# Summing a state-space scan over its states by accumulating transposes instead of identity matmuls

## What was changed

The matmul of identity by state becomes a transpose of each 128-token block of the state, accumulated in PSUM, so that y arrives with tokens on partitions and channels along the free axis. The same holds for the skip term. The z projection swaps its operands, so that silu(z) has tokens on partitions too. The y store writes two DMAs of 512-byte pieces in place of one. In the second phase the gated product has tokens on partitions, and so TensorE transposes it (16 blocks a chunk), ScalarE copies the blocks to `yT`, and `project` reads that; these parts are mixed with the experts of the chunk before.

```diff
--- before.py
+++ after.py
@@ -309,8 +309,9 @@
                     u, m = divmod(g, CT)
                     b, c, d = unit_of(u)
                     sp.wait_ge(y_taken, g + 1)
-                    sp.dma_start(y_dram[d][2 * c:2 * c + 2, :, m * T:(m + 1) * T].rearrange("h p n -> p h n"),
-                                 ys[:, g % 2, :].rearrange("p (h n) -> p h n", h=2)).then_inc(y_stored[g % 2], 16)
+                    for h in (0, 1):
+                        sp.dma_start(y_dram[d][2 * c + h].rearrange("p (t e) -> p t e", e=DI)[:, :, m * P:(m + 1) * P],
+                                     ys[:, g % 2, half(h)].rearrange("p (t e) -> p t e", e=P)).then_inc(y_stored[g % 2], 16)
 
                 def load_c(u, j, s):
 
@@ -383,8 +384,8 @@
 
                 steps(unit)
                 store_y(GROUPS - 1)
-                sp.wait_ge(y_stored[0], 16 * (GROUPS // 2))
-                sp.wait_ge(y_stored[1], 16 * (GROUPS // 2))
+                sp.wait_ge(y_stored[0], 32 * (GROUPS // 2))
+                sp.wait_ge(y_stored[1], 32 * (GROUPS // 2))
                 sp.wait_ge(sz_stored, 16 * NCH)
 
             @block.tensor
@@ -409,9 +410,11 @@
                         claim(key)
                         freed(pe, ("turn", q, 0))
                         freed(pe, ("turn", q, 1))
-                    at = (0 if kind == "xi" else DI) + m * P
                     for k in which:
-                        last = nc.tensor.matmul(bank(key)[:, :], w_in[:, k, at:at + P], xnT[:, k, :], start=(k == 0), stop=(k == KC - 1))
+                        if kind == "xi":
+                            last = nc.tensor.matmul(bank(key)[:, :], w_in[:, k, m * P:(m + 1) * P], xnT[:, k, :], start=(k == 0), stop=(k == KC - 1))
+                        else:
+                            last = nc.tensor.matmul(bank(key)[:, :], xnT[:, k, m * P:(m + 1) * P], w_in[:, k, DI:2 * DI], start=(k == 0), stop=(k == KC - 1))
                     if which[-1] == KC - 1:
                         last.then_inc(bank_full[PLACE[key] % 2], 1)
 
@@ -481,15 +484,17 @@
                     pe.wait_ge(hc_ready, r + 1)
                     if n == 0:
                         wait(pe, y_taken, g)
-                    for h in (0, 1):
-                        last = nc.tensor.matmul(y_ps[:, half(h)], ident[:, :], state[:, r % RING, half(h)], start=(n == 0), stop=(n == NS - 1))
+                    for k in range(TC // P):
+                        last = nc.tensor.matmul(y_ps[:, k * P:(k + 1) * P], state[:, r % RING, k * P:(k + 1) * P], ident[:, :], is_transpose=True,
+                                                start=(n == 0 and k % TT == 0), stop=(n == NS - 1), skip_group_check=True)
                     last.then_inc(reduced, 1)
 
                 def add_skip(g):
 
                     pe.wait_ge(skip_made, g + 1)
-                    for h in (0, 1):
-                        nc.tensor.matmul(y_ps[:, half(h)], ident[:, :], ys[:, g % 2, half(h)], start=False, stop=False, skip_group_check=True)
+                    for k in range(TC // P):
+                        nc.tensor.matmul(y_ps[:, k * P:(k + 1) * P], ys[:, g % 2, k * P:(k + 1) * P], ident[:, :], is_transpose=True,
+                                         start=False, stop=False, skip_group_check=True)
 
                 def pieces(u, j):
                     v, q, g = later(u), front_of(u), CT * u + j // NS
@@ -688,7 +693,7 @@
 
                     u, m = divmod(g, CT)
                     act.wait_ge(xc_done, u + 1)
-                    wait(act, y_stored[g % 2], 16 * (g // 2))
+                    wait(act, y_stored[g % 2], 32 * (g // 2))
                     nc.scalar.activation(ys[:, g % 2, :], xc[:, u % 2, m, :], ACT.Copy, scale=skip[:, unit_of(u)[2], m:m + 1]).then_inc(skip_made, 1)
 
                 def make_decay(s):
@@ -1058,6 +1063,7 @@
         yf = sb("yf", [P, 2, CT, T])
         yb = sb("yb", [P, 2, CT, T])
         sz = sb("sz2", [P, 2, CT, T])
+        yT = sb("yT", [P, TT, CT, P])
         xr = sb("xr", [P, 2, TT, DM])
         v = sb("v", [P, 2, TT, DM])
         result = sb("result", [P, 2, TT, DM])
@@ -1086,6 +1092,8 @@
         in_loaded = [sem(f"in2_loaded{k}") for k in (0, 1)]
         summed = sem("summed")
         gated = sem("gated")
+        turned = sem("turned2")
+        yT_taken = sem("yT_taken")
         proj_ready = sem("proj_ready")
         v_ready = sem("v_ready")
         stat_ready = [sem(f"stat_ready{k}") for k in (0, 1)]
@@ -1193,16 +1201,26 @@
 
         @block.tensor
         def _(pe):
-            def project(c, slot):
-
-                pe.wait_ge(gated, c + 1)
-                wait(pe, v_ready, 2 * c)
-                for t in range(TT):
-                    for k in range(CT):
-                        last = nc.tensor.matmul(pO[t // 2][:, (t % 2) * DM:(t % 2 + 1) * DM], yf[:, slot, k, t * P:(t + 1) * P], w_out[:, k, :],
-                                                start=(k == 0), stop=(k == CT - 1))
-                    if t % 2:
-                        last.then_inc(proj_ready, 1)
+            def turn(c, slot, t):
+
+                if t == 0:
+                    pe.wait_ge(gated, c + 1)
+                if t > 1:
+                    pe.wait_ge(yT_taken, TT * c + t - 1)
+                for k in range(CT):
+                    last = nc.tensor.transpose(pT[t % 2][:, k * P:(k + 1) * P], yf[:, slot, t, k * P:(k + 1) * P], ident[:, :])
+                last.then_inc(turned, 1)
+
+            def project(c, slot, t):
+
+                if t == 0:
+                    wait(pe, v_ready, 2 * c)
+                pe.wait_ge(yT_taken, TT * c + t + 1)
+                for k in range(CT):
+                    last = nc.tensor.matmul(pO[t // 2][:, (t % 2) * DM:(t % 2 + 1) * DM], yT[:, t, k, :], w_out[:, k, :],
+                                            start=(k == 0), stop=(k == CT - 1))
+                if t % 2:
+                    last.then_inc(proj_ready, 1)
 
             def transpose(c, slot):
 
@@ -1250,9 +1268,16 @@
 
             def body(c, slot):
                 more = exists(c, 1)
+                for t in range(TT):
+                    if more:
+                        turn(c + 1, 1 - slot, t)
+                    if t < TT - 1:
+                        pairs(c, slot, 0, range(t, t + 1))
+                    if more and t > 0:
+                        project(c + 1, 1 - slot, t - 1)
                 if more:
-                    project(c + 1, 1 - slot)
-                pairs(c, slot, 0)
+                    project(c + 1, 1 - slot, TT - 1)
+                pairs(c, slot, 0, range(TT - 1, TT))
 
                 pe.wait_ge(router_step, LINKS * (c + 1))
                 for t in range(TT):
@@ -1271,13 +1296,22 @@
 
             pe.wait_ge(w_loaded, 16 * (4 + NE))
             pe.wait_ge(made, 2)
-            project(0, 0)
+            turn(0, 0, 0)
+            for t in range(TT):
+                if t + 1 < TT:
+                    turn(0, 0, t + 1)
+                project(0, 0, t)
             transpose(0, 0)
             router(0, 0)
             run(pe, body)
 
         @block.scalar
         def _(act):
+            def turned_out(c, t):
+
+                act.wait_ge(turned, TT * c + t + 1)
+                nc.scalar.activation(yT[:, t, :, :].rearrange("p k n -> p (k n)"), pT[t % 2][:, :], ACT.Copy).then_inc(yT_taken, 1)
+
             def head(c, slot):
                 for k in range(KC):
                     act.wait_ge(x1T_ready, 2 * c + k + 1)
@@ -1286,12 +1320,17 @@
                 nc.scalar.activation(pr[:, :, :], lg[:, :, :], ACT.Exp).then_inc(pr_ready, 1)
 
             def body(c, slot):
+                if exists(c, 1):
+                    for t in range(TT):
+                        turned_out(c + 1, t)
                 act.wait_ge(cwT_ready, c + 1)
                 wait(act, item_ready, ITEMS * c)
                 nc.scalar.activation(cwT[:, :], pT[0][0:NE, :], ACT.Copy).then_inc(cwT_taken, 1)
                 if exists(c, 1):
                     head(c + 1, 1 - slot)
 
+            for t in range(TT):
+                turned_out(0, t)
             head(0, 0)
             run(act, body)
```

## What the kernel has to compute

```python
xz = jnp.einsum('bld,ed->ble', xn, in_proj_w)
xi, z = (xz[..., :D_INNER], xz[..., D_INNER:])
def _mamba_dir(xi, z, ...):
    ...
    def step(h, inp):
        xt, dlt, bt, ct = inp
        h = jnp.exp(dlt[:, :, None] * A) * h + (dlt * xt)[:, :, None] * bt[:, None, :]
        return (h, jnp.einsum('bdn,bn->bd', h, ct))
    ...
    y = ys.transpose(1, 0, 2) + Dp * xc
    return y * jax.nn.silu(z)
...
y = 0.5 * y_f + 0.5 * y_b[:, ::-1]
return jnp.einsum('bld,ed->ble', y, out_proj_w) + residual
...
x = _layernorm(x + mamba(x)); x = _layernorm(x + moe(x))
```

## Baseline

| what | before |
|---|---|
| median of 3 runs | 4543.51 us |
| profiled execution: its own time / its span | 4546.19 us / 4544.4 us |
| TensorE matmul busy (PE) | 3963.9 us, 87% |
| VectorE busy (DVE) | 4050.9 us, 89% |
| ScalarE busy (ACT) | 2146.3 us, 47% |
| GpSimd busy (POOL) | 3529.4 us, 78% |
| DMA moved | 822.31 MB, mean 181 GB/s |
| store of y (`y_dir<-ys`), issue to landing | 6.8 us, 64 times |

### One profiled run, no edit

One profiled execution on the slowest core, in us unless ns is written; L12 is line 12 of the kernel. 1 busy time (PEld: TensorE's weight loads), 2 busy tenths in 40 slices (PEclk: granted clock), 3 DMA queues, 4 the chain that ended last, 5 costly groups with the idle time before them and its releaser, 6 DMA issues. The chain is left out here.

```text
span 4544.4 us, 35311 instructions
## 1 busy us (share of the span) xinstructions
PE 3963.9 (87%) x9971; PEld 1713.6 (38%) x10112; DVE 4050.9 (89%) x3419; ACT 2146.3 (47%) x2860; POOL 3529.4 (78%) x1573
## 2 busy tenths in 40 slices
PE   7888898889898989898999899988888775999998
PEld 3333333333333333333333333333333223555554
DVE  1799999999999999999999999999999994777776
ACT  4565556555655565556555655554555430000000
POOL 0799999999999989998999899999999992322220
PEclk9899999999999999999999999999999997999999
DMA  4556565656565656565656565655555554212120
GB/s 129 178 196 217 196 217 195 218 195 218 196 217 195 219 194 217 196 221 192 217 196 222 191 213 196 219 195 198 201 202 186 189 186 158 111 74 111 74 79 14
DMA packets 262616, 822.31 MB, mean 181 GB/s; under 512 B 29704, under 2 KB 56848, under 8 KB 254256
## 3 DMA queue, kind: packets, MB, share of 16 engines
q1 hardware_dynamic: 262448, 820.35, 53.1%
HBM read 742.66 MB, written 77.59 MB: 180 GB/s over the span
## 5 line engine op out<-in xcount | busy, mean ns | idle before, releaser
L974 POOL TENSOR_TENSOR state<-state,c_sb 128x1024 f32<-128x1024 f32 x1024 | 2448.4, 2409 | 291.6 <-ACT carry L715 174.1
L485 PE MATMUL y_ps<-state,ident 128*128 128x512 f32 x4096 | 2005.1, 616 | 73.4 <-ACT ys L707 51.2
L701 ACT ACTIVATE decay<-delta,neg_a 128x1024 f32<-128x1024 f32 x832 | 946.6, 1139 | 599.2 <-DVE state L890 540.5
L485 PEld LDWEIGHTS y_ps<-state,ident 128*128 128x128 f32 x4096 | 793.5, 197 | 1086.7 <-issue 932.7
L869 DVE TENSOR_TENSOR u_ps<-dx,u_ps 128x1024 f32<-128x1024 f32 x832 | 1007.2, 1211 | 51.5 <-PE u_ps L474 51.5
L890 DVE TENSOR_TENSOR_SCAN state<-decay,carry,u_ps 128x1024 f32<-128x1024 f32 x416 | 976.3, 2347 | 14.8
L890 DVE TENSOR_TENSOR_SCAN state<-decay,u_ps 128x1024 f32<-128x1024 f32 x416 | 951.3, 2287 | 14.4
L474 PE MATMUL u_ps<-parts,row_sel 128*128 128x512 bf16 x1539 | 490.8, 395 | 356.6 <-DVE state L890 326.9
L1237 PE MATMUL pE<-w_exp,x1T 128*128 128x512 f32 x1024 | 481.2, 622 | 52.4 <-DVE v L1401 52.4
L474 PEld LDWEIGHTS u_ps<-parts,row_sel 128*128 128x128 bf16 x1664 | 134.6, 99 | 928.4 <-DVE state L890 626.7
L1171 POOL TENSOR_SCALAR rs<-mv 128x4 f32<-128x4 f32 x32 | 7.4, 230 | 583.2 <-DVE mv L1317 583.2
(11 more groups left out here) (111 smaller groups left out, 3321.8 us busy)
## 6 DMA issues: line engine op xcount, KB each, us to landing
c_sb<-bc_rows SPq DMA_DIRECT2D x1024, 512.0 KB, 5.9
decay<-bc_rows SPq DMA_DIRECT2D x192, 512.0 KB, 3.8
y_dir<-ys SPq DMA_DIRECT2D x64, 512.0 KB, 6.8
win<-xi_all SPq DMA_DIRECT2D x24, 1030.0 KB, 7.8
xi_all<-xi_out SPq DMA_DIRECT2D x16, 1024.0 KB, 10.2
silu_z<-sz SPq DMA_DIRECT2D x16, 1024.0 KB, 7.6
yf<-y_dir SPq DMA_DIRECT2D x16, 1024.0 KB, 4.9
yb<-y_dir SPq DMA_DIRECT2D x16, 1024.0 KB, 7.1
```

The costliest lines, as they stand in the source:

```text
L485: last = nc.tensor.matmul(y_ps[:, half(h)], ident[:, :], state[:, r % RING, half(h)], start=(n == 0), stop=(n == NS - 1))
L701: nc.scalar.activation(decay[:, s % DECAYS, :], delta[:, g % 2, :], ACT.Exp, scale=neg_a[:, unit_of(u)[2], m, n:n + 1]).then_inc(decay_rea ...
L974: nc.gpsimd.tensor_tensor(out=state[:, s % RING, :], in0=state[:, s % RING, :], in1=c_sb[:, s % CRING, :], op=ALU.mult).then_inc(hc_ready, 1)
```

## Timing with the edit

Slower: a run takes 0.95% more time than it did.

The changed kernel takes 4584.10 us (median of 4 runs, 4580.69 to 4585.36) against 4540.78 us before (4 runs, 4536.40 to 4544.27). The ratio is 1.0095, 95% interval 1.0077 to 1.0112: 0.95% slower.

What follows compares the result with a forecast made beforehand. VectorE was taken to bound the first phase, with TensorE and VectorE handing over to each other in the second. The terms summed as 4543.5 - 40 + 80 = 4584, with some allowance for a lower clock 4590 us, range 4530 to 4700.

Steps and rivals of the forecast that it cites:

- a margin of 6 us for the clock: Whole kernel: some allowance for a lower clock, taking the summed 4584 us to the forecast 4590 us.
- the gain of the first phase: First phase, sum over states: cheaper transposes relieve TensorE, and 40 us of that shortens the kernel.
- the loss of the second: Second phase: 5 us on each of 15 chunks, 75 us, plus 5 us on the unhidden first chunk, 80 us.
- TensorE's relief of some 860 us: First phase: the sum takes 0.92 us a step instead of 1.76, over 1024 steps, nearly all off the path.
- the 51.5 us in which VectorE waited for TensorE: First phase, before the drive multiply: claimed as VectorE's only idle time that TensorE causes; 40 us expected back.
- The price of a transpose: First phase, sum over states: a 128x128 transpose costs 0.11 us, eight cost 0.92 us a step.
- the last half of the projection comes 7.1 us later: Second phase, each chunk: transposes 1.8 us and mixed-in expert items 5.3 us delay VectorE's residual, statistics and norm.
- shift by three expert items: Second phase, projection: three mixed-in items of 1.76 us delay its last half by 5.3 us, partly taken up.
- The y stores: First phase: stores in 512-byte pieces run beside a queue with slack and cost 0.
- a warning that half came true: First phase: transposing keeps the clock lower, other matmuls double, and the kernel ends near 4700 us; chance 0.3.
- The strongest way to a faster kernel: Both phases: interleaving absorbed at 2 us a chunk (30 us), first phase gives 75 us: 4500 us; faster 0.24.

## Afterwards

### Why the prediction was right

The prediction was 4590 us, range 4530 to 4700, slower with a chance of 0.71; measured were 4584.10 us, 1.0095 (1.0077 to 1.0112) of before. The direction held, and so did the mechanisms of the two phases: the net of them was forecast as +40 us and came to +43.3 us by the medians, +37.1 us by the two profiled executions. That the sum of its terms, before a margin of 6 us for the clock, was 4584 us to the microsecond is luck; by the profiled executions the gain of the first phase was put 8 us too high (40 against 31.8), the loss of the second 11 us too high (80 against 68.9), and the two nearly cancel.

**The main cause.** The second phase became 68.9 us longer, because the projection was mixed with expert items of the chunk before. With what is mixed in, the projection comes to VectorE 6.9 us later in a chunk (14.0 us from its start to its end, against 7.17 us); VectorE's waits for it between 3800 and 4540 us rose from 3.1 to 85.8 us, and TensorE, with its three banks full, then waits for VectorE. With the same transposes put in one block ahead of the expert items the kernel took 4515.14 us, 69 us less, and was faster than before (0.9946, 0.9929 to 0.9962). The order alone, with the transposes left out, cost 38 us; the transposes added 29.7 us in the mixed order and 0.2 us in a block, by one profiled execution each (32.4 and 1.6 us by the medians).

**The first phase: right, the gain somewhat too large.** It was said that VectorE bounds it, that TensorE's relief of some 860 us is nearly all off the path, and that 40 us of it would show, most of the 51.5 us in which VectorE waited for TensorE. TensorE's busy time for the sum fell by 780 us and the phase by 31.8 us; those waits fell from 51.5 to 20.8 us. With the sum made of products in place of transposes, 24.2 us of it went away again. Taking most of TensorE's transposes away as well moved the end of the phase by only 5.0 us more. The 51.5 us were not all to be had: 13.4 us of them are one wait, and it is there after the change too (13.3 us). Nor were they VectorE's only idle time that TensorE causes, as was said: VectorE also waits 63.8 us for results of the convolution, 41.5 us of it in one wait, and 63.4 us after the change.

**The price of a transpose: right.** 0.11 us for 128x128 was read from seven neighbours of the kernel before, and eight made 0.92 us a step. In the changed kernel seven weight loads of the sum follow each other in 0.79 us. At the half clock eight transposes take 1.97 us, so over all steps the sum's busy time was 1.20 us a step, and its relief 780 us where 860 were forecast. Being off the path, this did not matter.

**The second phase: right in mechanism, somewhat too large.** It was said that the last half of the projection comes 7.1 us later (6.9 measured), that 5 us of it reach each of 15 chunks and 5 us the first chunk: 80 us. Measured were 4.1 us a loop, 8.1 us at the start of the phase, 7.4 us at its end, and 68.9 us in all. Where the prediction was thin is in how the 5 us split up. It named the transposes as 1.8 us a chunk beside the more important shift by three expert items, 5.3 us. In the runs the order alone cost 38 us and the transposes nearly as much, 29.7 us: what was absorbed was the shift by the items, and the transposes came through whole. It did not say that this 1.8 us costs nothing in the other order, since TensorE has a pause to fill: 52.4 us of waits in the second phase without transposes in a block, 39.7 us with them. Nor did it name the half clock behind a pause, at which four expert instructions took up to 3.78 us instead of 1.88 us.

**The y stores: nothing, as said.** Two stores of 256 KB a group landed 5.8 us after their issue, one of 512 KB 6.8 us; the DMA share of the steady stretch is 0.62 against 0.61, and no wait of GpSimd for C's rows appears in either kernel's list.

**The clock: a warning that half came true.** It was given a chance of 0.3 that the clock would be kept lower and TensorE then be the bound, near 4700 us. The granted clock did fall, 0.96 to 0.87, but because TensorE was idle more of the time: with each transpose made twice it was 0.95, with ordinary products 0.96, with most transposes left out 0.76. And it cost the first phase nothing that shows, since TensorE was no longer near the bound: at 0.76 the kernel took 4585.75 us, as the changed kernel does. The Trainium skill, "TensorE: Matmul & The Clock Gate", Part 4, says that transposes do not count as busy in the same way. The 0.95 with transposes (TensorE busy 2106 us of 2400) against the 0.96 with products (2166 us) does not bear that out in this kernel, and the measurement decides.

**The other side.** The strongest way to a faster kernel was put as an interleaving that is absorbed (30 us) and a first phase that gives 75 us, 4500 us. Neither happened: the first phase gave 31.8 us, and 36.8 us even with most of the sum's transposes left out, and the interleaving was what cost.

### What to carry to other kernels

Where two engines hand work back and forth through few banks, put the step that the other engine is waiting for first and whole; mixing it with filler whose banks are only freed by that same engine delays the hand-over by the filler and then stalls the first engine anyway. Judge added work and its order apart: here 28 us of transposes were nearly free in one place (0.2 us, 1.6 us by the medians) and cost 29.7 us in another. And before counting on a large saving on one engine (780 us here), look at how long the bounding engine waits for it (51.5 us): in this kernel that wait bounded what came back (31.8 us).

### What the runs showed of the hardware

A shorter pause can pay twice. Adding 28 us of transposes, with the projection in one block, shortened TensorE's pauses by 12.7 us and the 1024 expert instructions by 18.4 us, as the granted clock of that stretch rose from 0.95 to 0.98, so that the second phase took 794.9 us with them and 794.7 us without. Behind its 13 pauses of 3.5 to 3.8 us the kernel without the transposes took 3.56 to 3.78 us for four expert instructions; behind 14 pauses of 2.6 to 2.7 us the kernel with them took 1.98 to 3.05 us.

A float32 transpose of 128x128 stands as one instruction, 0.11 us from the next at the full clock, and a float32 product of the same block with the identity as two; over 1024 steps the sum's busy time was 1225 us against 2053 us. Transposes held the clock up about as products do (0.95 and 0.96, with TensorE busy 2106 and 2166 us of 2400).

Transposes of float32 add up in PSUM over the 16 states of a sum. The same transpose made twice in a row, the second without clearing, gave an output as if it had been added once; why is open.
